# A fused transformer stage, first loop: the last state pair of the scan weighted and summed by VectorE in place of TensorE, with a new order of work on every engine

### What is the reference?

```python
def _selective_scan(x, delta, A_log, B_mat, C_mat, D_vec):
    A = -jnp.exp(A_log)
    c0 = C_mat[0]
    def step(h, inp):
        x_t, d_t = inp
        h = h * jnp.exp(A * d_t[..., None]) + (x_t * d_t)[..., None] * B_mat
        y_t = h @ c0
        return (h, y_t)
    ...
    return y + x * D_vec
gate = jax.nn.sigmoid(x @ W_gate.T + b_gate)
x_proj, delta_proj = jnp.split(x @ W_in.T + b_in, 2, axis=-1)
delta = jax.nn.relu(delta_proj)
ss = _selective_scan(x_proj, delta, A_log, B_mat, C_mat, D_vec)
return gate * ss @ W_out.T + b_out
```

### What was edited?

State pair 7 gets a buffer of its own (`gV`). VectorE weights its two states itself with two fused multiply-adds, the first of which reads TensorE's bank. GpSimd adds the two halves of its sum (`pool_join`), so that VectorE adds one half in place of two. TensorE keeps pairs 0 and 6. The step functions of all four engines are put in a new order; cut to its core:

```diff
-BY_PE = tuple(q for q in range(NPAIR) if q not in BY_POOL)
+BY_DVE = 7
+BY_PE = tuple(q for q in range(NPAIR) if q not in BY_POOL and q != BY_DVE)
+NSUM = NADD + 1
 ...
+        gV = sb("gV", [P, 2, TS])
 ...
     def dve_scan(dve, J, q):
-        if q in BY_PE:
+        if q == BY_DVE:
+            dst = gV
+            if J:
+                dve.wait_ge(S["y_state"], J)
+        elif q in BY_PE:
 ...
+    def pool_join(pool, J):
+        pool.wait_ge(S["pacc_done"], NSUM * J + NADD)
+        pool.tensor_tensor(yac[:, 0, :], yac[:, 0, :], yac[:, 1, :], ALU.add).then_inc(S["pacc_done"], 1)
 ...
     def dve_step(dve, G):
 ...
+        if Z is not None:
+            dve.wait_ge(S["y_full"], NPE * (Z + 1))
+            dve.wait_ge(S["scan_done"], NST * Z + 2 * BY_DVE + 1)
 ...
+            n = 2 * BY_DVE
+            dve.scalar_tensor_tensor(out=yg[:, Z % CB, :], in0=gV[:, 0, :], scalar=w_st[:, Z % CB, n:n + 1], in1=ps_y[:, :],
+                                     op0=ALU.mult, op1=ALU.add).then_inc(S["y_read"], 1)
+        if A is not None:
             dve_keys(dve, A, 1)
+        if Z is not None:
+            dve.wait_ge(S["y_read"], Z + 1)
+            dve.wait_ge(S["scan_done"], NST * Z + 2 * BY_DVE + 2)
+            n = 2 * BY_DVE + 1
+            dve.scalar_tensor_tensor(out=yg[:, Z % CB, :], in0=gV[:, 1, :], scalar=w_st[:, Z % CB, n:n + 1], in1=yg[:, Z % CB, :],
+                                     op0=ALU.mult, op1=ALU.add).then_inc(S["y_state"], 1)
+        if J is not None:
+            dve_scan(dve, J, 0)
 ...
-            dve.tensor_tensor(yg[:, Z % CB, :], ps_y[:, :], yac[:, 0, :], ALU.add).then_inc(S["y_read"], 1)
-            dve.wait_ge(S["y_read"], Z + 1)
-            dve.tensor_tensor(yg[:, Z % CB, :], yg[:, Z % CB, :], yac[:, 1, :], ALU.add).then_inc(S["y_summed"], 1)
+            dve.wait_ge(S["y_state"], Z + 1)
+            dve.wait_ge(S["pacc_done"], NSUM * (Z + 1))
+            dve.tensor_tensor(yg[:, Z % CB, :], yg[:, Z % CB, :], yac[:, 0, :], ALU.add).then_inc(S["y_summed"], 1)
```

More of the change, by code:

```diff
@@ L200, in loop1 @@
             "pj_full pj_act pj_dve delta_ready dx_ready gate_ready decay_ready scaled scan_done y_full pacc_done "
-            "y_read y_summed yg_ready").split()}
+            "y_read y_state y_summed yg_ready").split()}
         for n in ("cT_in", "cx_in", "x_in", "x_out"):
@@ L393, in main1 @@
      b_x, b_dl, b_gh, db_x, left_n, shifted, pairmask, diag, kcube, ksq, junk, s26, rat, rk, Gs, kvt, kse, xcur, xT, qT, bst, mv0, mv1,
-     ve0, ve1, rstd0, rstd1, nbias, mx, negm, rsum, rinv, pr, plm, pT, o_sb, oT, lnh, xb, hT, delta, dx, gate, abuf, gL, gP, yac, yg) = (
+     ve0, ve1, rstd0, rstd1, nbias, mx, negm, rsum, rinv, pr, plm, pT, o_sb, oT, lnh, xb, hT, delta, dx, gate, abuf, gL, gV, gP, yac, yg) = (
         v[k] for k in (
@@ L397, in main1 @@
             "b_x b_dl b_gh db_x left_n shifted pairmask diag kcube ksq junk s26 rat rk Gs kvt kse xcur xT qT bst mv0 mv1 "
-            "ve0 ve1 rstd0 rstd1 nbias mx negm rsum rinv pr plm pT o_sb oT lnh xb hT delta dx gate abuf gL gP yac yg").split())
+            "ve0 ve1 rstd0 rstd1 nbias mx negm rsum rinv pr plm pT o_sb oT lnh xb hT delta dx gate abuf gL gV gP yac yg").split())
     ps_k = [v["ps_kv"][0][:, i, :] for i in range(2)]
@@ L601, in pe_step @@
     def pe_step(pe, G):
+        A, C, J, Z, g, sc = at(G)
+        if A is not None:
+            pe_scores(pe, A)
         A, C, J, Z, g, sc = at(G - 1)
@@ L606, in pe_step @@
         if A is not None:
-            pe_scores(pe, A)
             pe_keys(pe, A, 0)
+        A, C, J, Z, g, sc = at(G - 1)
+        if A is not None:
+            pe_gram(pe, A, 0)
+        A, C, J, Z, g, sc = at(G)
         if C is not None:
-            pe_gram(pe, C, 1)
             pe.wait_ge(S["lnh_ready"], C + 1)
@@ L620, in pe_step @@
             pe_project(pe, "delta", J)
-        if Z is not None:
-            pe_states(pe, Z, 6)
+        if C is not None:
+            pe_gram(pe, C, 1)
         if A is not None:
@@ L633, in pe_step @@
         if Z is not None:
-            pe_states(pe, Z, 7)
+            pe_states(pe, Z, 6)
         if A is not None:
             pe_keys(pe, A, 2)
+        if C is not None:
+            pe_gram(pe, C, 2)
+            pe_key_sums(pe, C)
+        if J is not None:
+            pe_project(pe, "gate", J)
+        if A is not None:
             pe.wait_ge(S["pT_ready"], A + 1)
@@ L647, in pe_step @@
         if C is not None:
-            pe_gram(pe, C, 2)
-            pe_key_sums(pe, C)
+            pe_gram(pe, C, 3)
         if J is not None:
-            pe_project(pe, "gate", J)
+            pe_states(pe, J, 0)
         if A is not None:
@@ L656, in pe_step @@
             last.then_inc(S["oT_full"], 1)
-        if C is not None:
-            pe_gram(pe, C, 3)
+        if g == 0 and sc >= 2:
+            pe_out(pe, sc - 2, 0)
         if g == SG - 1 and sc < NS - 1:
             pe_queries(pe, sc + 1, 0)
+        if C is not None:
+            pe_finish(pe, C)
         if A is not None:
@@ L666, in pe_step @@
         if g == 0 and sc >= 2:
-            pe_out(pe, sc - 2, 0)
+            pe_out(pe, sc - 2, 1)
+        if g == SG - 1 and sc < NS - 1:
+            pe_queries(pe, sc + 1, 1)
         if A is not None:
             pe_keys(pe, A, 3)
[L670 to L679, removed]
     def pe_home(J, q):
@@ L752, in act_step @@
         A, C, J, Z, g, sc = at(G)
+        if A is not None:
+            act.wait_ge(S["negm_ready"], A + 1)
+            if A:
+                act.wait_ge(S["pT_full"], A)
+            act.activation(pr[:, :], ps_s[:, 0:L], ACT.Exp, bias=negm[:, 0:1], scale=rstd0[:, 0:1],
+                           accum_out=rsum[:, 0:1]).then_inc(S["p_ready"], 1)
+        A, C, J, Z, g, sc = at(G - 1)
+        if A is not None:
+            act_gram(act, A, 0)
+        A, C, J, Z, g, sc = at(G)
         if C is not None:
@@ L758, in act_step @@
         if J is not None:
+            act_decay(act, J, 6)
             act_weigh(act, J, 4)
         A, C, J, Z, g, sc = at(G)
[L761 to L766, removed]
         if C is not None:
             act_square(act, C, 3, False)
-            act_gram(act, C, 1)
-        if Z is not None:
-            act_decay(act, Z, 7)
         if J is not None:
@@ L777, in act_step @@
             act.activation(delta[J % 2][:, :], ps_p, ACT.Relu, bias=b_dl[:, J % CB:J % CB + 1]).then_inc(S["pj_act"], 1)
+        if Z is not None:
+            act_decay(act, Z, 7)
         if A is not None:
             act_square(act, A, 0, True)
+        if C is not None:
+            act_gram(act, C, 1)
         if Z is not None:
@@ L783, in act_step @@
             act_normalise(act, C, 1)
-        if A is not None:
-            act_square(act, A, 0, False)
         if J is not None:
@@ L789, in act_step @@
             if J:
-                act.wait_ge(S["pacc_done"], NADD * (J - 1) + 1)
+                act.wait_ge(S["pacc_done"], NSUM * (J - 1) + 1)
             act.activation(dx[:, :], ps_p, ACT.Identity, bias=db_x[:, J % CB:J % CB + 1],
@@ L793, in act_step @@
             act_decay(act, J, 0)
+            act_decay(act, J, 1)
         if A is not None:
+            act_square(act, A, 0, False)
             act_square(act, A, 1, True)
-        if J is not None:
-            act_decay(act, J, 1)
-            act_decay(act, J, 2)
         if C is not None:
             act_gram(act, C, 2)
+        if J is not None:
+            act_decay(act, J, 2)
         if A is not None:
@@ L808, in act_step @@
             act.activation(gate[:, :], ps_p, ACT.Tanh, bias=b_gh[:, J % CB:J % CB + 1], scale=0.5).then_inc(S["pj_act"], 1)
+        if C is not None:
+            act_gram(act, C, 3)
+        if J is not None:
             act_weigh(act, J, 1)
+        if A is not None:
+            act_square(act, A, 2, True)
         if g == SG - 1 and sc < NS - 1:
             act_query(act, sc + 1, 0)
[L812 to L815, removed]
+        if J is not None:
+            act_decay(act, J, 4)
+            act_weigh(act, J, 2)
+        if g == SG - 1 and sc < NS - 1:
+            act_query(act, sc + 1, 1)
         if A is not None:
@@ L818, in act_step @@
         if J is not None:
-            act_decay(act, J, 4)
-            act_weigh(act, J, 2)
             act_decay(act, J, 5)
+            act_weigh(act, J, 3)
         if A is not None:
             act_square(act, A, 2, False)
[L824 to L831, removed]
             act.wait_ge(S["nbias_ready"], A + 1)
@@ L836, in act_step @@
                            scale=rstd1[:, 0:1]).then_inc(S["lnh_ready"], 1)
-        if J is not None:
-            act_decay(act, J, 6)
+            act_square(act, A, 3, True)
     def pool_ratio(pool, G, pair):
@@ L863, in pool_add @@
         else:
-            pool.wait_ge(S["pacc_done"], NADD * J + k)
+            pool.wait_ge(S["pacc_done"], NSUM * J + k)
```

(126 more changed lines are left out.)

### Where does the old version spend its time?

One profiled execution on the slowest core, in us unless ns is written; L12 is line 12 of the kernel. 1 busy time (PEld: TensorE's weight loads), 2 busy tenths in 40 slices (PEclk: granted clock), 3 DMA queues, 4 the chain that ended last, 5 costly groups with the idle time before them and its releaser, 6 DMA issues. The chain is left out here.

```text
span 1980.5 us, 41519 instructions
## 1 busy us (share of the span) xinstructions
PE 1776.9 (90%) x14324; PEld 1200.9 (61%) x14355; DVE 1579.4 (80%) x2913; ACT 1463.1 (74%) x3431; POOL 1214.5 (61%) x1332
## 2 busy tenths in 40 slices
PE   4999999999999999999999964369999999999974
PEld 2666666666666666666666532256777777777752
DVE  4449988888878878879889887446999999999964
ACT  2559987978979979889889977024777777777764
POOL 1536655656556556655656544147888888888851
PEclk8999999999999999999999987678999999999975
DMA  7423122122221221222112110200000000000000
GB/s 186 131 89 102 46 86 73 49 83 73 72 85 48 91 67 50 88 67 91 46 59 67 43 53 0 63 8 10 15 14 13 13 16 13 13 13 13 13 7 11
DMA packets 48370, 103.20 MB, mean 52 GB/s; under 512 B 6384, under 2 KB 25072, under 8 KB 43376
## 3 DMA queue, kind: packets, MB, share of 16 engines
q1 hardware_dynamic: 48240, 101.57, 16.0%
HBM read 93.03 MB, written 8.52 MB: 51 GB/s over the span
## 5 line engine op out<-in xcount | busy, mean ns | idle before, releaser
L865 POOL TENSOR_TENSOR yac<-yac,gP 128x1024 f32<-128x1024 f32 x128 | 302.4, 2363 | 147.7 <-ACT gP L704 146.5
L695 ACT ACTIVATE abuf<-delta,cols 128x496 f32<-128x496 f32 x512 | 330.7, 702 | 6.1 <-DVE yac L938 2.8
L938 DVE TENSOR_TENSOR_SCAN gP<-abuf,ps_s 128x512 f32<-128x512 f32 x256 | 293.7, 1200 | 1.1 <-POOL yac L865 0.6
L855 POOL TENSOR_TENSOR kcube<-kcube,ksq 128x512 f32<-128x512 f32 x128 | 163.5, 1277 | 212.7 <-ACT ksq L717 210.7
L516 PE MATMUL ps_kv<-w_k,cT 128*128 128x256 f32 x1024 | 255.2, 392 | 0.0
L528 PE MATMUL ps_kv<-kcube,cx 128*128 128x256 f32 x1024 | 244.0, 381 | 0.4 <-ACT Gs L743 0.4
L938 DVE TENSOR_TENSOR_SCAN gL<-abuf,ps_s 128x512 f32<-128x512 f32 x192 | 222.4, 1200 | 2.1 <-ACT abuf L695 2.1
L575 PE MATMUL ps_t<-gL,diag 128*128 128x512 f32 x384 | 187.1, 611 | 35.2 <-DVE gL L938 35.2
L516 PEld LDWEIGHTS ps_kv<-w_k,cT 128*128 128x128 f32 x1024 | 184.0, 189 | 48.9 <-issue 29.0
L528 PEld LDWEIGHTS ps_kv<-kcube,cx 128*128 128x128 f32 x1024 | 190.5, 190 | 32.2 <-issue 8.6
L588 PE MATMUL ps_kv<-hT,w_pT 128*128 128x512 f32 x384 | 185.4, 605 | 5.1 <-ACT gate L808 3.2
(11 more groups left out here) (312 smaller groups left out, 4150.1 us busy)
## 6 DMA issues: line engine op xcount, KB each, us to landing
cT<-in_h_ctxT SPq DMA_DIRECT2D x32, 1028.0 KB, 5.0
cx<-in_ctx SPq DMA_DIRECT2D x32, 1024.0 KB, 5.2
xT<-in_h_xT SPq DMA_DIRECT2D x8, 512.0 KB, 3.9
xcur<-in_x SPq DMA_DIRECT2D x32, 128.0 KB, 2.0
x_mid<-xb SPq DMA_DIRECT2D x16, 256.0 KB, 2.2
x_c<-x_mid SPq DMA_DIRECT2D x32, 128.0 KB, 2.0
out<-y SPq DMA_DIRECT2D x32, 128.0 KB, 1.7
kv_all<-vleft SPq DMA_DIRECT2D x8, 256.0 KB, 10.5
```

Of the source, the lines that this page charges most:

```text
L695: act.activation(abuf[q % 2][:, i, :].rearrange("p (b t) -> p b t", t=T)[:, :, 1:T], delta[J % 2][:, :].rearrange("p (b t) -> p b t", t=T) ...
L855: pool.tensor_tensor(t[:, :, :], t[:, :, :], ksq[:, :, :], ALU.mult).then_inc(S["k3_ready"], 1)
L865: pool.tensor_tensor(yac[:, :, :], yac[:, :, :], pool_home(q)[:, :, :], ALU.add).then_inc(S["pacc_done"], 1)
L938: dve.tensor_tensor_scan(dst[:, i, :], abuf[q % 2][:, i, :], ps_u[:, :], 0.0, ALU.mult, ALU.add).then_inc(S["scan_done"], 1)
```

### What were the times without the change?

| | before |
|---|---|
| time, median of 3 runs | 1979.27 us (1979.22 to 1980.74) |
| the profiled execution: time, span | 1982.29 us, 1980.5 us |
| PE busy | 1776.9 us (90%) |
| DVE busy | 1579.4 us (80%) |
| ACT busy | 1463.1 us (74%) |
| POOL busy | 1214.5 us (61%) |
| mean granted TensorE clock | 0.952 |

### What happened to the run time?

The kernel now needs 2.3% less time.

The changed kernel takes 1933.59 us (median of 4 runs, 1932.09 to 1937.71) where the kernel before takes 1979.24 us (1978.06 to 1980.74): a ratio of 0.9772, with a 95% interval from 0.9755 to 0.9790, or 45.7 us less. The span of the profiled execution falls from 1980.5 to 1930.3 us.

A forecast was written before the change was run, and what follows sets the result against it. TensorE was taken to bound the first loop's steady part. From 1979.3 us, 46 us come off and 9 us go back (5 waits, 4 last blocks), giving 1942 us; predicted 1940 us, between 1926 and 1976 us.

The forecast's parts named there:

- TensorE as the bound: Steady part of the first loop: TensorE busy all 200.00 us at full clock, VectorE 170.55 us of work, ScalarE 174.41.
- The size: First loop: one state pair, 1.72 us, leaves TensorE in 27 of 32 blocks, so 46 us leave the path.
- The 5 us that the forecast gave back to waits: Added back to the forecast time: 5 us for waits that do not close.
- The length of a step: Steady part of the first loop: a step takes 400/11 = 36.4 us, 34.7 us after the change.
- the other way: VectorE's 5.4 us idle per step stays, its step becomes 37.2 us, 1999 us in all; chance of slower 0.17.
- The new order helps: VectorE's wait for TensorE's transpose ahead of the oT copy, 18.5 us in eleven steps, gets a scan in front.
- The last blocks: End of the first loop: nothing won with TensorE half busy; VectorE's added work lies on the path, costing 4 us.
- VectorE's extra work: Per step: two multiply-adds (758 and 666 ns) replace one 692 ns addition, 0.73 us more, 31.8 us of work.

### Why was the prediction right?

The main cause of the measured 45.7 us is the time that left TensorE. One pair of the scan's states, four instructions in a scan block, no longer runs on the engine that sets the length of the full steps of the first loop (the 27 in which scan blocks finish beside attention and keys). Putting as much work back on TensorE, with every other engine as changed, brought the time back to 1.0015 of before [1.0005, 1.0025]. Moving the pair without any new order gave a ratio of 0.9807 [0.9785, 0.9829] (1941.6 us), where the whole change gave 0.9772 [0.9755, 0.9790], and the new order without the move gave 1.0018 [1.0007, 1.0029].

Point by point:

- **TensorE as the bound: right.** The forecast read it from TensorE's 200.00 us busy of 200 at the full clock (granted 1.00, 2.4 GHz), while VectorE and ScalarE had gaps. It holds in the changed kernel too: with most of pair 6 left out there, TensorE had 1.57 us a step less, and the kernel took 1888.5 us, 45 us less again, at 92% on VectorE and 94% on ScalarE. The Trainium skill, Perfetto Trace Analysis, section Identifying the Most-Contended Engine, says that the busy share of matmuls is no good measure of how close TensorE is to its peak, and to use MFU (the share of its peak arithmetic) and the busy share of weight loads instead. Weight loads were busy for only 127 us of 200 here; read as room left on TensorE, that would have misled. The distance from one start to the next in a packed row of instructions was the reading that held.
- **The size: 46 us forecast for the 27 full steps, 38.1 us measured (954.8 to 916.7 us).** What left TensorE was sized right. Added up from start to start over the 27 steps, the instructions of the state pairs take 141.6 us before and 95.3 us after, 46.3 us less. Of these 8.2 us came back on TensorE. The new order is 4.0 us of that: alone, without the move, it brings the 27 steps from 954.8 to 958.8 us with TensorE still busy throughout. What stands behind an instruction changes its distance to the next start; the two transposes of o hold 0.21 us in the old order (from 152.03) and 0.31 us in the new one (from 156.94). The other 4.2 us are a wait that has newly come up. The line of TensorE's timeline, in the changed kernel, with the idle time ahead of it in brackets:

```profile
599.55 1.08 PE L544 MATMUL ps_c<-Gs,wv 128*32 128x128 f32 x32
601.16 1.13 PE L679 MATMUL ps_m<-wv,oT 128*128 128x256 f32 x4 [0.53 <-DVE oT L1087]
```

  TensorE waits 0.53 us for VectorE's copy of the transposed attention output (oT) in about one step of four; the profile shows 3.7 us of such idle time in the 27 steps, and the distance to that product grew by 4.2 us in all. The 5 us that the forecast gave back to waits had the right kind and about the right size; the 4.0 us of the new order it did not have.
- **The length of a step: 36.4 us forecast, 35.4 us measured.** The forecast divided 400 us by eleven steps; 400 us hold 11.3 of them. The 46 us do not rest on this, but VectorE's work in a step and the other way (VectorE's waits stay, 1999 us) were worked out from it.
- **"The new order helps, because VectorE's wait for the transpose of the attention output (oT) gets a scan in front of it": wrong as a reason.** With the pair moved and the old order kept, that wait fell from 18.5 us in eleven steps to 0.0 all the same. It was not the time of a round trip. It was the time that the transpose stood in TensorE's queue behind other work. Before, VectorE has o ready 3.9 us ahead of its transpose (641.56 + 0.46 to 645.96):

```profile
641.56 0.46 DVE L1028 TENSOR_SCALAR o_sb<-ps_m,rinv 128x256 f32<-128x256 f32 x1
645.96 0.38 PE L655 MATMUL ps_m<-ident,o_sb 128*128 128x128 f32 x2
```

  and with the pair moved alone the transpose is done before VectorE comes to it:

```profile
628.13 0.38 PE L656 MATMUL ps_m<-ident,o_sb 128*128 128x128 f32 x2
629.76 0.41 DVE L1058 COPY oT<-ps_m 128x256 f32<-128x256 f32 x1
```

  Counted from VectorE's last wait for TensorE ahead of it (the product of x and delta, L997 before), the transpose starts 10.0 us later before and 8.3 us later with the pair moved: the 1.7 us of the pair, which is more than the wait of 1.5 us. VectorE's own way to the copy grew by 1.0 us besides. For the same reason the way to 1999 us did not come: it took VectorE's 5.4 us of idle time in a step to be fixed, and over the 27 steps that time was 5.0 us a step before and 3.1 us after. The order is worth something beside the move: by one profile each, the first loop ends at 1203.6 us with both and at 1210.7 us with the move alone. Without the move it costs: 1248.2 us with the order alone, 1242.6 us before.
- **The last blocks: +4 us forecast, -2.0 us measured.** The forecast put VectorE's extra work on the path there. From TensorE's products for the attention scores of group 31, which stand at the head of a step, to the end of the first loop, the move alone costs 1.9 us (158.8 to 160.7), half of what was forecast, and the order alone costs 1.8 us (160.6); both together save 2.0 us (156.9). So the two do not add up here, and why was not traced.
- **The start: nothing forecast, nothing measured.** All six kernels profiled here reach the scores of group 4 between 131.1 and 132.8 us.
- **VectorE's extra work: 0.73 us a step forecast, 0.45 measured, and the terms came out otherwise.** Its work in the 27 full steps (third number behind the comma, before and after):

```profile
152.03:1106.82 954.79, 954.79 (x5290) 605.19 (x5289) 820.22 (x1200) 836.95 (x2092) 570.28 (x433) 1.00 0.21 69
...
156.94:1073.63 916.69, 912.98 (x5183) 584.15 (x5182) 832.25 (x1226) 836.34 (x2090) 617.32 (x459) 1.00 0.21 73
```

  went from 30.4 to 30.8 us a step. But the second multiply-add took 1632 ns and not 666, and in the changed kernel an update of kv grew by 0.7 us while the small product that masks the last token (plm) shrank by 1.2 us. The groups of 500 to 900 us, two before and two after:

```profile
L980 DVE TENSOR_SCALAR plm<-shifted,pr 128x128 f32<-128x128 f32 x11 | 19.1, 1740 | 0.0
L1010 DVE SCALAR_TENSOR_TENSOR kv_all<-kvt,pairmask,kv_all 128x128 f32<-128x128 f32 x11 | 4.1, 370 | 0.0
...
L1060 DVE SCALAR_TENSOR_TENSOR kv_all<-kvt,pairmask,kv_all 128x128 f32<-128x128 f32 x12 | 13.2, 1099 | 0.0
L1019 DVE TENSOR_SCALAR plm<-shifted,pr 128x128 f32<-128x128 f32 x12 | 7.0, 587 | 0.0
```

  That the sum stayed small is luck. It mattered little: putting the load back on TensorE left VectorE 2.7 us a step above the order alone, and the full steps took 958.8 us in both.
- **The second loop: nothing forecast, -11.2 us in the two profiles.** Its code is the same in all six kernels profiled here, and it took between 726.7 and 737.9 us; the trace of the kernel before has the longest of them. Part of the gap between the two profiled spans (50.2 us) is of this kind, and it made the result look better than the first loop alone, which won 39.0 us.

So the cause was forecast rightly and in its right size, 46 us. That 1940 us came out near the 1933.6 us measured is in part luck: 9 us were given back, 5 to waits and 4 to the last blocks, and 8.2 us did come back, but in the full steps; the last blocks lost nothing, and the second loop was shorter in the profile of the changed kernel.

### What carries over to other kernels?

When one engine is packed without a gap, work taken from it is worth nearly its full distance from start to start, as long as the engine that takes it over still fits in the shorter step: 1.4 of 1.72 us here, with VectorE going from 85% to 90%. Idle time of another engine that is put down to the packed engine can be queueing and not latency: see how long the packed engine's input had been ready. Here it shrank by itself when the load did, and filling it with a new order won nothing as long as TensorE was full (the first loop ended 5.6 us later); once the pair had left, the same order was worth 7.1 us of the first loop. Two orders are compared at marks that stand at the same place of a step in both: cut at the transposes of o, which the new order moved back, the start seems 4.9 us slower and the end 5.8 us faster, and cut at the scores it is 0.1 and 2.0 us.

### What did the runs show of the hardware?

VectorE's multiply-add with both tensors in SBUF waits for GpSimd. VectorE and GpSimd in the changed kernel's timeline, in order of start:

```profile
650.05 2.36 POOL L873 TENSOR_TENSOR yac<-yac,gP 128x1024 f32<-128x1024 f32 x1 [0.91 <-ACT gP L711]
651.07 0.75 DVE L1043 SCALAR_TENSOR_TENSOR yg<-gV,cols,ps_t 128x512 f32<-128x512 f32 x1 [0.66 <-PE ps_t L578]
...
652.34 1.85 DVE L1051 SCALAR_TENSOR_TENSOR yg<-gV,cols,yg 128x512 f32<-128x512 f32 x1
652.37 1.27 POOL L863 TENSOR_TENSOR kcube<-kcube,ksq 128x512 f32<-128x512 f32 x1
653.61 1.72 POOL L878 TENSOR_TENSOR yac<-yac 128x512 f32<-128x512 f32 x1
```

The multiply-add that reads PSUM ran in 0.75 us beside a GpSimd addition. The same operation with SBUF operands alone took 1.85 us beside a GpSimd product: it ended 0.55 us after that product (654.19 against 653.64), somewhat less than its own time when undisturbed (0.75 us at the least over 32), and GpSimd's join behind it took 1.72 us, where its shortest is 1.27. Where it started 0.31 us ahead of the GpSimd product (at 620.84 us) and not 0.03 us, it was the other way round: the multiply-add took 0.92 us and the product 1.75. The scans, which read one SBUF and one PSUM tensor, kept their 1.2 us (1.22 us the longest of 512). The Trainium skill, SBUF — State Buffer, section Who interferes with whom, says that a VectorE instruction with two SBUF inputs contends with a GpSimd instruction that reads SBUF, while one with a single SBUF input outside the two-port modes does not; the trace agrees, with 1.85 against 0.75 us. By that the small plm product, which reads one SBUF tensor, would be in a two-port mode. No run here shows the mode; what they show is 1.59 us beside a GpSimd addition in the kernel before, and 0.27 us at the least.

The second loop's time varies with the clock that TensorE is granted while that loop fills. The two kernels run it 39 us apart. Two stretches of the kernel before, of 10 and of 40 us:

```profile
1330.00:1340.00 10.00, 9.74 (x69) 7.70 (x67) 4.76 (x16) 2.79 (x8) 6.95 (x14) 1.00 0.06 16
...
1340.00:1380.00 40.00, 35.61 (x438) 26.22 (x439) 24.98 (x59) 16.83 (x39) 27.53 (x41) 0.79 0.03 8
```

and the same stretches of the kernel after, 39 us earlier:

```profile
1291.00:1301.00 10.00, 9.74 (x69) 7.80 (x67) 5.42 (x17) 2.79 (x8) 7.65 (x15) 1.00 0.05 15
...
1301.00:1341.00 40.00, 35.19 (x486) 26.35 (x486) 31.44 (x70) 21.59 (x52) 33.28 (x47) 1.00 0.03 9
```

In the first 10 us both stand at the same place, with 69 matmuls. Then TensorE falls back to the lower level (1.2 GHz) for part of the stretch in the kernel before and gets through 438 matmuls; in the kernel after it stays at 2.4 GHz and gets through 486, and VectorE, ScalarE and GpSimd get through more as well. At the same distance behind the first loop, the other four traces have a granted clock of 1.00 (load put back, and TensorE relieved further; second loop 727.1 and 727.7 us) and of 0.96 (move alone and order alone; 729.6 and 730.8 us), so over the six traces the loop is longer the lower that clock: 726.7 us at 1.00 and 737.9 at 0.79 are the two ends. TensorE was busy for 9.74 us of 10 ahead of both stretches shown, so these rows show no cause for the difference, and what decides it was left open.
